# Base products taken from the raw rows, with a precomputed mixer matrix

### What does this kernel compute?

```python
h = _L0_tok_ref(log_dt, x, B, inv_A_real, A_imag, 1024)          # 128 rows of 1024
h = concatenate([h, txt], axis=1)                                # 256 rows
h = h + _L0_attn_ref(_layernorm(h), ...)                         # the mixer
h = h + _L0_ffn_ref(_layernorm(h), gate_w, base_w, base_b, lora_A, lora_B)

def _L0_attn_ref(x, ...):
    h = x @ Win.T + bin                                          # 1024 -> 128
    for each of 4 layers:
        h = h + sconv(silu(layernorm(h)), ...) * sc_lin          # a linear recurrence over the rows
        h = h + silu(layernorm(h) @ W1.T + b1) @ W2.T + b2       # 128 -> 512 -> 128
    return layernorm(h) @ Wout.T + bout                          # 128 -> 1024

def _L0_ffn_ref(x, ...):
    gate_logits = x @ gate_w.T                                   # 8 experts, the best 2 are kept
    weights = softmax of the best 2
    low = x @ lora_A.T                                           # 8 x rank 16
    return x @ base_w.T + base_b + 2.0 * (weights * low) @ lora_B
```

### What does the change do?

The row that goes into the base product is the raw row plus the mixer's output, normalized. The change multiplies the two parts apart. The raw rows (with the mean over the features taken off) go through the base, low-rank and gate weights early: the text rows in the first block, between the blocks of token products, the token rows between the units of the layers. The output matrix of the mixer (with its biases and the last layer's scale folded in) is multiplied with the same weights once, as `mixed_w`. A tile then needs one product of 128 with `mixed_w`, and the scale by the row's reciprocal deviation comes last: ScalarE scales the early products (`part`), GpSimd adds the row to them, and VectorE joins them with the late product. All these products are float32 and no longer split float32r, so the splitting of weights, its ring of loads, and the products that only kept the clock (`keep_clock`) are gone. The hidden products of a unit use two banks of PSUM instead of four.

```diff
+PIECES = [slice(0, HALF), slice(HALF, VOC), slice(VOC, VOC + AG)]
+TEXT_PRODUCTS = [0, 2, 2, 3, 2, 3, 2, 3, 2, 3, 2, 3, 2, 3, 10, 6]
+JOB_TILES = {1: 0, 2: 2}
+FILL = [(0, 0, 0), (0, 0, 0), (0, 0, 5), (5, 8, 12), (12, 15, 20), (20, 25, 29), (29, 32, 36), (36, 40, 44), (44, 51, 52, 60, 64, 72)]
...
+            def text_product(at):
+                k, c = divmod(at, KC)
...
+                if c == 0:
+                    pe.wait_ge(weights_in[h], 16)
+                    if k == 0:
+                        pe.wait_ge(proj_moved, BATCH)
+                    else:
+                        pe.wait_ge(r0_moved, min(k, BATCH * HALVES))
+                mm = pe.matmul(dst, xT[:, b, c], weights[:, c, PIECES[h]], start=c == 0, stop=c == KC - 1)
...
             for n in range(N_BLOCK):
                 expand(n)
+                text_products(sum(TEXT_PRODUCTS[:n]), sum(TEXT_PRODUCTS[:n + 1]))
...
-            def split_low(n):
-                raw, at = piece(n)
-                pool.wait_ge(hi_made, n + 1)
-                pool.tensor_tensor(wf[:, 1, at], raw, wf[:, 0, at].bitcast(F32), ALU.subtract).then_inc(lo_made, 1)
...
+            def result_bias(t):
+                pool.tensor_tensor(row[:, t], row[:, t], base_bias[:], ALU.add).then_inc(h2_b_made, 1)
+
+            def result_part(t):
+                pool.wait_ge(h2_b_made, t + 1)
+                pool.wait_ge(scaled_made, HALVES * (t + 1))
+                pool.tensor_tensor(part[:], part[:], row[:, t], ALU.add).then_inc(part_made, 1)
...
+            def finish(t):
                 for h in range(HALVES):
-                    dve.wait_ge(x_hi_made, half_made(t, h))
-                    dve.tensor_tensor(x_lo[:, p, half(h)], x_ps[:, half(h)], x_hi[:, p, half(h)].bitcast(F32), ALU.subtract
-                                      ).then_inc(x_lo_made, 1)
...
+                    dve.wait_ge(r_done, HALVES * t + h + 1)
+                    dve.wait_ge(part_made, t + 1)
+                    dve.scalar_tensor_tensor(row[:, t, half(h)], r_ps[t % 2][:, half(h)], r_rstd[:, t:t + 1], part[:, half(h)],
+                                             ALU.mult, ALU.add).then_inc(result_made, 1)
...
-            def split_high(n):
-                load, k = divmod(n, SPLITS)
-                raw, at = piece(n)
-                if k == 0:
-                    act.wait_ge(load_in[load % LOAD_RING], 16 * (load // LOAD_RING + 1))
-                act.activation(wf[:, 0, at], raw, ACT.Copy).then_inc(hi_made, 1)
...
+            def scaled_rows(t):
+                if t > 0:
+                    act.wait_ge(result_made, HALVES * t)
                 for h in range(HALVES):
-                    act.wait_ge(x_turned, half_made(t, h, 1))
-                    act.activation(x_hi[:, p, half(h)], x_ps[:, half(h)], ACT.Copy).then_inc(x_hi_made, 1)
...
+                    act.activation(part[:, half(h)], r0[t][:, half(h)], ACT.Copy, scale=r_rstd[:, t:t + 1]).then_inc(scaled_made, 1)
...
                 for j in js:
+                    if j >= 2:
+                        pe.wait_ge(s_made, FC * u + j - 1)
                     pe.matmul(m_ps[j][:, 0:SEQ], w1[:, l, j * P:(j + 1) * P], y2[:], start=True, stop=True).then_inc(m_done, 1)
...
+            def jobs(lo, hi):
+                for at in range(lo, hi):
+                    k, c = divmod(at, KC)
+                    which, cols, _ = job(k)
+                    if c == 0:
+                        pe.wait_ge(tokens_centered, BATCH)
+                        if k >= 2:
+                            pe.wait_ge(job_moved, k - 1)
+                    rows = wpT[:, c] if which == 0 else kT[:, (which - 1) * KC + c]
+                    mm = pe.matmul(job_bank(k), rows, weights[:, c, cols], start=c == 0, stop=c == KC - 1)
...
+            def output(t):
+                pe.wait_ge(z_made, t + 1)
+                if t > 0:
+                    pe.wait_ge(h2_made, HALVES * t)
                 for h in range(HALVES):
-                    wide(y_ps, z_hi[:], z_lo[:], WF_OUT, True, True, [h]).then_inc(y_done, 1)
+                    pe.matmul(y_ps[:, half(h)], z[:, t % 2], wp[:, half(h)], start=True, stop=True).then_inc(y_done, 1)
...
+            def base(t):
...
+                for h in range(HALVES):
+                    mm = pe.matmul(r_ps[t % 2][:, half(h)], z[:, t % 2], mixed_w[:, half(h)], start=True, stop=False)
+                mm.then_inc(base_done, 1)
...
                 if two is not None:
                     hidden(two)
                     back(two)
+                jobs(FILL[i][0], FILL[i][1])
                 center_mix(one)
-
...
+                if i == 1:
+                    turn_output()
+                    mean_tokens()
+                jobs(FILL[i][1], FILL[i][2])
...
-            slots(pe, slot)
+            for t in range(TILES):
+                after = min(2, TILES - 1 - t)
+                if after > 0:
+                    output(t + 1)
+                if t == 0:
+                    jobs(FILLS[3], FILLS[4])
+                turn_low(t)
+                low_output(t)
+                if t == 0:
+                    jobs(FILLS[4], FILLS[5])
+                if after > 0:
+                    base(t + 1)
+                if after > 1:
+                    turn_mixed(t + 2)
+                    turn_zn(t + 2)
```

More of the change, by code:

```diff
@@ L254, in tokens_and_projection @@
         win_in = sem(ctx, "win_in")
+        weights_in = [sem(ctx, f"weights_in{k}") for k in range(len(PIECES))]
+        late_in = sem(ctx, "late_in")
+        text_summed = sem(ctx, "text_summed")
+        text_diag_made = sem(ctx, "text_diag_made")
+        proj_moved = sem(ctx, "proj_moved")
+        r0_done = sem(ctx, "r0_done")
+        r0_moved = sem(ctx, "r0_moved")
         text_in = [sem(ctx, f"text_in{b}") for b in range(BATCH)]
@@ L687, in _ @@
                 act.activation(winc[:, 4 * k:4 * k + 4], bank, ACT.Copy).then_inc(winc_made, 1)
+            act.wait_ge(trig_made, TRIGS)
+            for b in range(BATCH):
+                sum_text(b)
             for k in range(2 * BATCH):
@@ L694, in _ @@
                     round_turns(q + 1)
+                    if q == 0:
+                        for i in range(BATCH):
+                            move_projected(i)
                     sines(q + 1)
-                    while GROUPS[group][0] + GROUPS[group][1] <= (q + 1) * H_CHUNK:
-                        move_tokens(group)
-                        group += 1
                 else:
                     act.activation(warm[:], half_pi[:], ACT.Silu)
-            for g in range(group, len(GROUPS)):
+                if q == 1:
+                    move_r0(0)
+                move_tokens(2 * q)
+                if q >= 2:
+                    move_r0(q)
+                move_tokens(2 * q + 1)
+                if q == 1:
+                    move_r0(1)
+            for g in range(2 * N_CHUNK, len(GROUPS)):
                 move_tokens(g)
@@ L783, in _ @@
                 project(i)
+            assert sum(TEXT_PRODUCTS) == BATCH * len(PIECES) * KC
             for n in range(N_BLOCK):
                 expand(n)
+                text_products(sum(TEXT_PRODUCTS[:n]), sum(TEXT_PRODUCTS[:n + 1]))
             pe.wait_ge(dve_tables, TABLES * N_CHUNK)
@@ L794, in _, with layers_and_experts @@
                 turn_projected(i)
-def layers_and_experts(nc, sb, psum, sem, experts, row_bias, row, hT, ident, center, center_sc, minus_half, vec, b1_sb,
-                       w1, w2, rot, rotation_products, rate, state0, late_items, kT, winc, bin_sb, wf, out):
+def layers_and_experts(nc, sb, psum, sem, row, hT, ident, center, center_sc, minus_half, minus_mean, vec, b1_sb, w1, w2, rot,
+                       rotation_products, rate, state0, late_items, kT, winc, bin_sb, weights, wout, wb, bout, base_bias, r0_text, out):
     with ExitStack() as ctx:
@@ L832, in layers_and_experts @@
         late_rstd = buf("late_rstd", [P, 1])
+        lift = buf("lift", [P, P])
+        not_first = buf("not_first", [P, 1])
+        wp = buf("wp", [P, VOC])
+        wp_sum = buf("wp_sum", [P, HALVES])
+        wp_mean = buf("wp_mean", [P, 1])
+        wpT = buf("wpT", [P, KC, P])
+        mixed_w = buf("mixed_w", [P, VOC + AG])
+        r0_tokens = buf("r0_tokens", [P, BATCH, VOC + AG])
+        r0 = [(r0_tokens, r0_text)[t % 2][:, t // 2] for t in range(TILES)]
         f_stats = buf("f_stats", [P, 6])
@@ L843, in layers_and_experts @@
         r_ve = buf("r_ve", [P, 1])
[L844 to L847, removed]
+        r_rstd = buf("r_rstd", [P, TILES])
+        part = buf("part", [P, VOC])
         top = buf("top", [P, EXPERTS])
@@ L1164, in low_rank @@
                 dve.wait_ge(weight_made, t + 1)
-                dve.wait_ge(low_turned, t + 1)
+                if t > 0:
+                    dve.wait_ge(low_turned, t)
                 dve.tensor_tensor(low[:].rearrange("p (e r) -> p e r", e=EXPERTS), ag[:, 0:ER].rearrange("p (e r) -> p e r", e=EXPERTS),
```

(93 more changed lines are left out.)

532 lines of the change are left out of this document (241 added, 291 removed).

### Where does the old version spend its time?

The page is one execution under the profiler, slowest core; times in us unless marked ns, Lnnn a source line. Parts: engine busy times, 40 slices in busy tenths (PEclk is TensorE's granted clock), DMA queues, the critical chain, the costliest instruction groups (busy, mean ns, idle before and its releaser), DMA issues.

```text
span 252.2 us, 3348 instructions; the slowest of 8 cores (249.8 to 252.2 us)
## 1 busy us (share of the span) xinstructions
PE 186.7 (74%) x1040; PEld 160.0 (63%) x1040; DVE 177.2 (70%) x358; ACT 109.1 (43%) x271; POOL 138.1 (55%) x226
## 2 busy tenths in 40 slices
PE   0297483837986795566667475757999999999994
PEld 0256482837985694464646364646878888888883
DVE  0999999999964746959495969683677564583602
ACT  3995366666545446636465555524510112101000
POOL 3885696969823797948667574832451405104000
PEclk9999755555559889959587959589999999999999
DMA  4891000000001990031252000000000020200202
GB/s 86 230 304 62 3 3 0 0 0 3 0 0 33 278 313 6 4 116 27 88 131 99 0 3 0 0 1 1 0 3 0 0 86 0 83 4 0 83 0 83
DMA packets 4385, 13.45 MB, mean 53 GB/s; under 512 B 912, under 2 KB 1296, under 8 KB 4112
## 3 DMA queue, kind: packets, MB, share of 16 engines
q1 hardware_dynamic: 4368, 13.24, 17.4%
HBM read 11.14 MB, written 2.10 MB: 52 GB/s over the span
## 4 chain that ended last, share of the span: by engine, by line
PE 30%; POOL 15%; DVE 12%; issue 8%; ACT 2%; POOLq 0%; DVEq 0%; ACTq 0%
PE banks L1494 22%; POOL wf L1015 4%; DVE scan_gain L1260 4%; POOL rotation_products L105 4%; POOL l_rstd L1010 3%; DVE turned_y L1255 2%; PE banks L1526 1%; PE banks L1441 1%; PE banks L1511 1%; POOL rot L108 1%; DVE conv L1264 1%; PE banks L1425 1%; POOL row L1032 1%; POOL rot L107 1%; PE banks L1416 1%
## 5 line engine op out<-in xcount | busy, mean ns | idle before, releaser
L733 PE MATMUL k_ps<-xs,ys 128*64 128x32 f32 x256 | 29.9, 293 | 14.3 <-DVE ys L584 10.8
L733 PEld LDWEIGHTS k_ps<-xs,ys 128*64 128x64 f32 x256 | 28.5, 224 | 15.7 <-DVE ys L584 15.0
L1494 PE MATMUL banks<-wf,x_hi 128*128 128x512 f32 x128 | 36.1, 399 | 0.0
L1494 PEld LDWEIGHTS banks<-wf,x_hi 128*128 128x128 f32 x128 | 23.1, 189 | 4.8
L1010 POOL TENSOR_TENSOR l_rstd<-var,minus_half 128x2 f32<-128x2 f32 x16 | 11.2, 701 | 25.6 <-ACT squares L1304 25.4
L1015 POOL TENSOR_TENSOR wf<-wf_raw,wf 128x472 fp32r<-128x472 f32 x18 | 24.8, 1405 | 0.5 <-POOL rot L108 0.5
L1260 DVE TENSOR_TENSOR_SCAN scan_gain<-rate,state,turned_y 128x256 f32<-128x256 f32 x16 | 22.3, 1435 | 0.0
L1304 ACT ACTIVATE squares<-banks,eps_part 128x128 f32<-128x128 f32 x32 | 11.4, 366 | 22.2 <-PE banks L1431 21.4
L1450 PE MATMUL banks<-y2l,w 128*128 128x256 f32 x64 | 20.9, 483 | 0.0
L1494 PE MATMUL banks<-wf,x_lo 128*128 128x512 f32 x64 | 20.4, 390 | 0.0
L1431 PE MATMUL banks<-center_sc,mix 128*128 128x128 f32 x32 | 6.3, 324 | 18.2 <-DVE mix L1268 18.2
(11 more groups left out here) (229 smaller groups left out, 474.4 us busy)
## 6 DMA issues: line engine op xcount, KB each, us to landing
wf_raw<-in_experts SPq DMA_DIRECT2D x8, 708.0 KB, 5.4
w<-in_w_t SPq DMA_DIRECT2D x2, 1024.0 KB, 11.3
out<-row SPq DMA_DIRECT2D x8, 256.0 KB, 2.0
row<-in_txt SPq DMA_DIRECT2D x2, 512.0 KB, 7.0
kT<-in_row_bias SPq DMA_DIRECT2D x2, 512.0 KB, 10.7
win_sb<-in_win_t SPq DMA_DIRECT2D x1, 512.0 KB, 4.2
par<-in_tok_a SPq DMA_DIRECT2D x2, 128.0 KB, 3.5
c_in_sb<-in_tok_c SPq DMA_DIRECT2D x4, 64.0 KB, 2.7
```

Source lines behind the costliest of these rows:

```text
L733: mm = pe.matmul(k_ps[g % 2][0:NB, first + h], y[:, r, h].rearrange("p a b -> p (a b)"), x[:, r, h].rearrange("p b a -> p (b a)"), start=T ...
L1494: mm = pe.matmul(dst[:, half(h)], x, w, start=(start and k == 0), stop=(stop and k == 2))
```

### How long did it take before?

| | before |
|---|---|
| time, median of 3 runs | 256.94 us (253.42 to 263.1) |
| the profiled execution | 253.99 us, span of its slowest core 252.2 us |
| TensorE busy | 186.7 us (74%) |
| VectorE busy | 177.2 us (70%) |
| GpSimd busy | 138.1 us (55%) |
| ScalarE busy | 109.1 us (43%) |
| mean granted TensorE clock, slowest core | 0.838 |

### What was predicted before the run?

The prediction took TensorE to set the kernel's end before the change, mostly through base products. It summed 256.9 - 33 (last stretch) + 7 (front), with 0 for the layers, to 231 us, range 219 to 244.

### Faster or slower?

Run time went up by 8.3%.

The change made the kernel slower: 276.47 us (median of 4 runs, 276.19 to 295.12) against 256.06 us (253.42 to 263.1), a ratio of 1.083 with a 95% interval of 1.071 to 1.0951. The profiled execution took 276.19 us, with a span of 274.4 us against 252.2 us. In some executions of every kernel here a part of the cores shows a lower granted clock and a longer span; such executions are left out of the ratios, and where hardly any execution of a run is free of them, the median span of its other cores is given instead.

The account below looks back on a forecast made before the run.

Parts of the forecast that it names:

- The price of a product: Added full-precision float32 products: 0.85 us for one of 512 columns, 0.25 us for one of 136 columns.
- The first block: Front of the kernel: 32 wide and 16 narrow text products need 31 us, partly in TensorE's idle time; plus 7 us.
- The layers: Units of the layers: POOL's splitting goes, 32 wide and 12 narrow products (30 us) come; 0, give or take 6 us.
- Behind the layers: From the last mixer product to the end: base products leave, 50 us instead of 83; minus 33 us.
- The rival: Clock stays at half in the front: +35 us instead of 7, units 1 us longer; about 267 us; slower had 0.04.

### Why was the prediction wrong?

The prediction was 231 us, 25 us less than before, with 0.92 on faster; the kernel took 276.5 us, 20 us more. The main cause of the measured outcome is TensorE's time for the early float32 products: the products of the text rows in the first block, and those of the token rows and the mixer's output matrix ("jobs" in the kernel) between and behind the units of the layers. With one text product in eight, and the wide ones among the jobs cut from 512 to 128 columns, and every wait of the new kernel kept, the kernel took 246.3 us instead of 276.5. The change moved the base products away from the end, but it did not make TensorE's work smaller. By the traces, the 64 products of 512 columns of a core's four tiles cost 3 x 0.23 us each before (24 split products took 5.5 us), 44 us in all. As whole float32 products they cost 0.86 us each, 55 us, and the mixer matrix brings 16 more (14 us) and eight late ones (7 us), 76 us in all. TensorE's busy time rose from 186.7 to 217.6 us, although the small products of the first block fell by 11 us with the clock. The Trainium skill, page "FP8 and Floating Point Precision", section "TensorE Precision Notes", says that true float32 goes through the array in 4 passes. The traces agree: 0.86 us against 0.23 us for one float32r product of the same 512 columns, 3.7 times as long.

Three terms of the sum failed, and the largest is the stretch behind the layers. Step by step:

- *The price of a product.* The prediction put a 512-column float32 product at 0.85 us and a 136-column one at 0.25 us, an estimate from the rows of the feed-forward products. Measured: 0.86 and 0.25 us at the full clock. The size was right, and the totals for the text products and for those in the layers with it, but in part by luck. The rows give 385 to 483 ns as the mean length of one record, and a float32 product stands as two records that overlap with their neighbours; at the full clock four products of 256 columns (eight records) take 1.73 us, which is 0.43 us each. What was wrong is how much of these products would hide.
- *The first block, +7 us predicted, +23.4 us measured.* The prediction set the text products against the idle time before the small products and against their shrinking with the clock. That part came out: the small products shrank (29.9 to 18.5 us of busy time), and 16 x 1.1 us of small products and 31 us of text products are 49 us in one queue, 8 us more than the 41 us that VectorE's pace had given the whole stretch. What failed are two things that the prediction did not price at all. The text rows are turned by full products, with a sum on ScalarE ahead, and the small products began at 37.0 us instead of 29.3; with the text rows turned by plain transposes, as before, they began at 28.5 us and the layers 5.4 us earlier. And a sum waited 3.95 us for ScalarE to empty its bank, with a granted clock of 0.50 behind it; with the sum moved out one step earlier, the layers began 7.4 us earlier and the kernel took 270.1 us.
- *The layers, 0 predicted, +12 us measured.* The mechanism was seen: GpSimd's splitting left the chain, and wide products came into it. In the last units these two are about even, as predicted: a unit took about 9 us with jobs of 128 columns and 11.7 to 13.3 us with the whole ones, against 12 us before. The error lies in the first three units, 41.3 us after against 30.4 us before. With jobs of 128 columns they still took 38.1 us, so most of it is not the jobs. The prediction left out what makes the mixer matrix and centers the token rows: 4.1 us of products that prepare the mixer matrix in the first unit, 3.8 us of products for the means of the tokens in the second, and the centering on VectorE in the third, for which TensorE waited 1.55 us. The trace shows these in the queue; no run took them out, so their share is not shown.
- *Behind the layers, -33 us predicted, -13.2 us measured.* This is the term with the largest error. The prediction added up TensorE's products, 41 us, and about 9 us of waits, 50 us in all; the stretch took 69.5 us. The prediction also took nearly all of the 83 us before for base products, which were 63% of the chain from 166 us on; the rest, about 30 us, could not go with them. Only its first 31 us, up to 236 us, are a queue of TensorE. The 38 us behind them go by steps from engine to engine: the last sums of the four tiles start at 238.61, 249.71, 260.49 and 270.25 us, 10 to 11 us apart, for 5.4 us of products a tile at the full clock. The mixer's normalization for a tile starts only behind the base products of the tile before it, and then come gate, turn, scaling, GpSimd's add and last sum, one after another. TensorE is busy for 22 of these 38 us, but it was granted 0.83 and then 0.71 of its clock from 240 us on, against 1.00 until then. With jobs of 128 columns the whole stretch shrank by 2.2 us only, where 10 us of products were cut, and with GpSimd's adds on an eighth of the columns by 4.3 us. So the leftover products of the token rows were cheap there, and the steps of the tiles were not. How the other 15 us or so of the error split among the steps and the lower clock was read from the trace and not tried.
- *The rival.* The prediction named as its way to a slower kernel that the clock would stay at half in the first block, 267 us. The clock rose instead, to 0.92 and 1.00 from 60 us on, and the kernel was slower all the same. The rival that was missing is the plain one: the clock rises, and the queue is too long even so.

Taken together: with the early products cut as far as these runs cut them, the rest of the change (no splitting, a shorter last stretch) leaves the kernel about 8 us faster than before, as 246.3 us against 254 us shows, and the early products cost 30 us.

### What carries over to other kernels?

Before work is moved into an engine's idle time, add up that engine's whole queue in the stretch that receives it, with all that prepares the new work, and compare the sum with the pace that another engine gives. Idle time counted before the move is an upper bound, and work that stands in the same queue as the chain of waits hides only where the chain runs over another engine. Count the passes: three float32r products with the split already paid for (0.69 us) cost less than one true float32 product (0.86 us). And a last stretch of few tiles is priced by the steps of one tile from engine to engine, once its bulk work is gone, not by the sum of products.

### What did the runs show that was not expected?

- Cutting a product's columns can cost as much as it saves. With text products of 128 instead of 512 columns TensorE was busy for 10.00 of 10 us in both stretches from 70 to 90 us and yet got a clock of 0.50; with 512 columns it was busy for 9.82 and 10.00 us and got 1.00. The end did not move (277.67 against 276.5 us). The Trainium skill, page "TensorE: Matmul & The Clock Gate", section "What's actually happening", says that the clock gate goes by how busy the array has been. The busy time in the records was nearly the same in both runs, so it did not tell which level the engine got here.
- One idle time of 3.95 us of TensorE in the first block, in a queue that was otherwise full, had 0.50 of the clock behind it for about 8 us. With ScalarE emptying that bank one step earlier the kernel took 6 us less, more than the idle time itself.
- VectorE's scans of 256 elements, two per unit, took 1.3 to 1.4 us together in all eight units of the kernel after. In the kernel before they took 1.34 us in the first unit, where GpSimd had no splitting to do, and 3.2 to 3.5 us in the last five, beside GpSimd's splitting and row additions. That GpSimd's work lengthened them fits both traces; no run tried it alone.
